# Router stage of a graph-attention and mixture-of-experts layer: second gates one group later, first gates at the head of a round, roots and statistics by group

### Which function is being tuned?

```python
# x = x + graph attention (layernorm(x)); then, on layernorm(x):
mu = jnp.mean(x, axis=-1, keepdims=True)
var = jnp.mean(jnp.square(x - mu), axis=-1, keepdims=True)
xn = (x - mu) * jax.lax.rsqrt(var + EPS) * gamma + beta
logits = jnp.einsum('bsd,de->bse', xn, Wr) + br
top_vals, top_idx = jax.lax.top_k(logits, K)          # K = 2 of E = 8
w = jax.nn.softmax(top_vals, axis=-1)
# y = sum over the two experts of w * expert(xn); 8192 tokens of 256 values
```

### What was edited?

In ScalarE's list the roots of the two chunks of a group are taken together in the even round, the first gates stand at the head of an odd round, and the second gates of a group come one group (two rounds) later; the tail after the loop holds three second gates. In VectorE's list the statistics of both chunks of a group are taken in the even round. The lists of GpSimd, TensorE and the DMA queue are as they were.

```diff
             for i in range(NC + 2):
-                if i < NC:
-                    root(i)
+                if i >= 2 * GROUP + 1 and i % GROUP == 1:
+                    first_gates((i - 2 * GROUP - 1) // GROUP)
+                if i % GROUP == 0:
+                    for c in range(i, min(i + GROUP, NC)):
+                        root(c)
                 if i >= 2:
                     turned(i - 2)
                     scored(i - 2)
                 if i >= 3:
                     read(i - 3)
-                if i >= 2 * GROUP + 1 and i % GROUP == 1:
-                    first_gates((i - 2 * GROUP - 1) // GROUP)
-                if i >= 3 * GROUP + 1 and i % GROUP == 1:
-                    second_gates((i - 3 * GROUP - 1) // GROUP)
+                if i >= 4 * GROUP + 1 and i % GROUP == 1:
+                    second_gates((i - 4 * GROUP - 1) // GROUP)
             read(NC - 1)
             first_gates(NG - 1)
-            for g in range(NG - 2, NG):
+            for g in range(NG - 3, NG):
                 second_gates(g)
...
             for c in range(NC):
-                measure(c)
+                if c % GROUP == 0:
+                    for n in range(c, c + GROUP):
+                        measure(n)
                 if c:
                     normalise(c - 1)
                 if c >= 2 * GROUP and c % GROUP == 0:
```

### What does the profiler show before the change?

How to read it: one execution, slowest core, us unless ns; L and a number is a source line. 1 busy time by engine, 2 the same in 40 slices (tenths; PEclk the granted TensorE clock), 3 DMA queues, 4 the chain that set the end, 5 groups by cost and what they waited for, 6 DMA issues and landing times. The chain is left out here.

```text
span 2939.5 us, 101694 instructions
## 1 busy us (share of the span) xinstructions
PE 2630.0 (89%) x44926; PEld 2473.2 (84%) x44926; DVE 2504.3 (85%) x3205; ACT 2423.1 (82%) x3931; POOL 560.3 (19%) x458
## 2 busy tenths in 40 slices
PE   7869999999999999999999999999965509999997
PEld 3669999999999999999999999999952208888886
DVE  6989989999999999989999999999964417777775
ACT  6499999999999999999999999999943305566554
POOL 0000000000000000000000000000003663656565
PEclk9989999999999999999999999999986659999999
DMA  6858667675766667666575666662222347877863
GB/s 148 108 102 159 90 92 89 82 85 76 96 78 80 82 83 95 72 82 81 80 96 67 89 81 83 80 87 37 46 62 91 111 153 179 179 177 176 182 163 86
DMA packets 416092, 300.13 MB, mean 102 GB/s; under 512 B 306428, under 2 KB 376452, under 8 KB 407108
## 3 DMA queue, kind: packets, MB, share of 16 engines
q0 software_dynamic: 43200, 109.24, 31.6%
q1 hardware_dynamic: 372452, 184.39, 29.8%
HBM read 385.01 MB, written 129.30 MB: 175 GB/s over the span
## 5 line engine op out<-in xcount | busy, mean ns | idle before, releaser
L687 ACT ACTIVATE g_step<-src,dsharp 128x512 fp8e4<-128x512 f32 x3072 | 1895.2, 713 | 11.9 <-PE g_acc L844 10.4
L844 PE MATMUL g_acc<-V,g_B 128*128 128x130 f16 (+1 forms) x20480 | 1009.1, 210 | 65.9 <-DVE g_B L751 39.6
L844 PEld LDWEIGHTS g_acc<-V,g_B 128*128 128x128 fp8e4 x20480 | 973.4, 97 | 76.7 <-issue 76.3
L844 PE MATMUL g_acc<-V,g_step 128*128 128x130 f16 (+1 forms) x20480 | 1003.3, 209 | 20.7 <-issue 20.3
L844 PEld LDWEIGHTS g_acc<-V,g_step 128*128 128x128 fp8e4 x20480 | 969.8, 97 | 23.4 <-issue 23.1
L751 DVE TENSOR_TENSOR g_B<-g_step,g_A 128x2048 uint32<-128x2048 uint32 x256 | 584.3, 2283 | 17.0 <-ACT g_A L698 7.3
L757 DVE TENSOR_TENSOR g_step<-g_B,g_A 128x2048 uint32<-128x2048 uint32 x256 | 584.3, 2282 | 1.1
L730 DVE TENSOR_SCALAR g_step<-src,ndst 128x512 fp8e4<-128x512 f32 x1024 | 427.0, 478 | 30.5 <-PE g_acc L844 28.9
L59 POOL DMA_DIRECT2D adj_scratch<-in_adj x128 | 116.7, 913 | 1740.7 <-DVE g_B L751 1671.5
L1400 POOL DMA_INDIRECT out<-e_y,e_rows x156 | 294.3, 1886 | 218.6 <-ACT e_y L1437 162.9
L741 DVE TENSOR_SCALAR g_A<-raw 128x2048 fp8e4<-128x2048 fp8e5 x224 | 272.6, 1217 | 0.0
(11 more groups left out here) (173 smaller groups left out, 1857.3 us busy)
## 6 DMA issues: line engine op xcount, KB each, us to landing
adj_scratch<-in_adj POOLq DMA_DIRECT2D x128, 512.0 KB, 8.8
e_rows<-slot_scratch SPq DMA_DIRECT2D x39, 516.0 KB, 4.1
e_w1raw<-in_L_ffn_W SPq DMA_DIRECT2D x39, 512.0 KB, 5.2
e_w2raw<-in_L_ffn_W SPq DMA_DIRECT2D x39, 512.0 KB, 4.4
src<-src_scratch SPq DMA_DIRECT2D x16, 1024.0 KB, 11.3
p_xin<-in_x SPq DMA_DIRECT2D x16, 512.0 KB, 3.4
out<-g_sums POOLq DMA_DIRECT2D x16, 512.0 KB, 11.6
r_xs<-out SPq DMA_DIRECT2D x16, 512.0 KB, 4.2
```

Source lines behind the costliest of these rows:

```text
L687: last = nc.scalar.activation(step[Q % SETS][:, h, jj, :], src[c % 2][:, h, :], ACT.Sigmoid, bias=dsharp[:, QT * q + jj, h:h + 1], scale=S ...
L844: last = nc.tensor.matmul(acc[:, bank, at:at + hi - lo], mask[:, h, jj, t * P:(t + 1) * P], rows[:, lo:hi], start=(q == 0 and jj == 0 and ...
```

### How long did it take before?

| | us |
|---|---|
| median of 3 runs | 2937.03 |
| profiled execution | 2941.23 |
| its span | 2939.5 |
| router stage, about | 2186 to 2421 |
| of it TensorE matmul busy | 89.3 |
| of it VectorE busy | 91.7 |
| of it ScalarE busy | 56.2 |
| of it GpSimd busy | 125.8 |

### What did the forecast say?

GpSimd's in-order row scatters were taken to bound the router stage and so the kernel's end. 2937.0 + 10.2 (eight more scatters) - 1.3 (table load saved) = 2945.9 us; predicted 2946 us, range 2941 to 2950 us.

### Did it help?

Run time stayed within half a per cent, up by 0.29%.

The changed kernel takes 2946.16 us (median, 2944.65 to 2949.88), the kernel before, timed beside it, 2937.84 us (2936.48 to 2941.02): ratio 1.0029, 95% interval 1.0018 to 1.0040, so 8.3 us slower. The profiled execution's span is 2946.1 us, where it was 2939.5.

What follows compares the result with a forecast made beforehand.

Steps and rivals of the forecast that it cites:

- GpSimd's scatters set the end of the router stage: Router stage, about 2186 to 2421 us: GpSimd's 128 in-order row scatters set its end; delaying the last delays the kernel one for one.
- Eight more scatters at 1.28 us, 10.2 us: GpSimd after ScalarE's round 15: 64 scatters left where 56 were, eight more at 1.28 us each, costing 10.2 us.
- the 1.3 us credit: ScalarE, round 15: the gate releasing GpSimd's last scatters needs no 1.28 us table load in front, saving 1.3 us.
- earlier first gates give little: GpSimd in the router stage: after earlier first gates it still waits for a second gate nearly a round later; little gain.
- the rounds stay at 23.8 us: Router rounds: VectorE's serial loop keeps 23.8 us per group; measuring two chunks together moves 1.9 us of work, removes none.
- The rival by which shorter rounds would bring the time to 2935 us: Router rounds shorten, GpSimd's 3.7 us waits vanish in three groups, 11 us, giving about 2935 us; chance of faster 0.03.
- 64 scatters are left because GpSimd's order stands as it was: GpSimd after round 15: with its order unchanged, second choices of group 3 remain to be done, so 64 scatters instead of 56.

### Why was the prediction right?

The main cause of the 8.3 us (2937.84 to 2946.16 us, ratio 1.0029, 1.0018 to 1.0040): the second gates, made one group later, leave GpSimd with 64 of its 128 row scatters still to issue when round 15 of ScalarE's list ends, where it had 56; from then on GpSimd never waits. From the end of its last pause to the start of the next stage GpSimd took 75.9 us before and 85.9 us after. With the second gates alone put back the kernel took 2937.05 us beside 2938.6 us for the kernel before; with the late second gates as the only change to the kernel before it took 2948.79 us.

- That GpSimd's scatters set the end of the router stage, and that a delay there reaches the end one for one: held. The profiled spans end 518.7 us (before) and 519.2 us (after) after GpSimd's first instruction in the expert stage, and between 517.6 and 519.0 us after it in the four further kernels that were measured, while that instruction itself came between 2411.5 and 2446.2 us.
- Eight more scatters at 1.28 us, 10.2 us: held. They show as one longer pause, the third, 13.42 us where it was 3.69; the pauses within the stage add up to 38.3 us where they were 27.9, 10.4 more. The pause is early in the stage but is never made up, since the gates come every 23.9 us and a batch of 16 scatters takes only about 20.0: GpSimd is done before the next gate and waits for it. With the second gates two groups late the pause was 37.17 us, 80 scatters were left and the kernel took 2967.89 us: 29.3 us over the kernel before, for 24 scatters more, which at 1.28 us are 30.7, or 29.4 with the 1.3 us credit below.
- The credit of 1.3 us for a table load no longer in front of the releasing gate: within the round it is there. From the start of the score copy to the start of the releasing gate in round 15 ScalarE took 2343.92 - 2341.86 = 2.06 us before and 2340.03 - 2339.37 = 0.66 us after, 1.40 less. In the total it wasn't resolved: late second gates without it gave a ratio of 1.0039 (1.0028 to 1.0051) against 1.0029 (1.0018 to 1.0040) with it. Nor do single traces resolve it: GpSimd resumed in round 15 at 161.76 us from the start of the stage before and 159.60 after, but at 159.85 in the kernel with late second gates alone, which keeps the table load. The Trainium skill, "ScalarE: Activation LUTs", section "What ACT_TABLE_LOAD costs", gives about 1283 ns for the load and about 1380 ns more for a drain, 2.66 us for a switch. The trace agrees on the load (1.28 us) and shows no further gap: the read before it ends at 2342.61, the load stands at 2342.63 and the gate starts at 2343.92, so the measured 1.3 us decides.
- That earlier first gates give little: held. GpSimd still paused, 13.42 us and then about 4 us in each group, for a second gate. With the second gates put back and the first gates left early, its pauses from the third on were 3.5 to 3.9 us (3.7 before).
- That the rounds stay at 23.8 us: held to 0.1 us (23.9 between resumes). VectorE's waits for the scores and for the positions stayed at up to 6.4 and 5.7 us (6.2 and 6.0 before), and in one turn of its loop the half from placement to choice grew from 11.4 to 13.5 us while the other fell from 12.5 to 10.4: taking two chunks' statistics together moved work inside a serial loop and removed none. The rival by which shorter rounds would bring the time to 2935 us fell with this. The grouping with the early first gates, without the late second gates, came to a ratio of 0.9994 (0.9984 to 1.0004).
- One step was argued too narrowly: that 64 scatters are left because GpSimd's order stands as it was. With its second choices moved one group later in its list as well the kernel took 2947.86 us, and 64 scatters were again left. What counts is how many scatters have their gate when the pacing rounds end.

The sum, 2937.0 + 10.2 - 1.3 = 2945.9 us, was met at 2946.16 us. As a difference it said 8.9 us, and 8.3 were measured. The kernel before alone had medians of 2937.03, 2937.84 and 2938.6 us in three sets of executions, so the nearness to a few tenths is luck. The forecast put 0.15 on less than 0.2%; the measured 0.29% lies beyond, but the interval begins at 0.18%.

### What carries over to other kernels?

Where an engine at the end of a pipeline is paced by the rounds of others and then drains its list, count the work it has left when the last pacing round ends, and price a reordering by that count. Here moving the release of one kind of work one group (two rounds) later left 8 scatters more, 10 us, however short the waits look afterwards, and two groups later left 24 more. Making the first gates and the statistics earlier gave nothing that could be told from zero (0.9994), which fits VectorE's serial loop setting the pace of the rounds.

### What did the runs show that was not expected?

- The second group of lateness costs twice the first: 8 and then 16 scatters. The prediction has nothing on this; it was worked out before that kernel ran, and the run bore it out (2967.89 us). Before, the last pause stood ahead of a group's first scatters; one group late it stands ahead of a second batch that comes earlier in the list by 8, and each further group moves it by a whole round of 16 (56, 64, 80 scatters left).
- The profile's releaser was wrong by one engine in the changed kernel: it named slots that ended 0.37 us before the resume, while the gate ended 0.78 us before it, as the gate does in the kernel before (0.80). Where GpSimd really waited for slots in round 15 it took 0.77 us from the slots' end to the scatter: with the second gates put back (2335.55 to 2336.32) and with GpSimd's list shifted too (2342.97 to 2343.74). At the first scatter of the changed kernel it took 1.03 us (2221.87 to 2222.90).
- The start of the router stage moves by itself: ScalarE's first table load in it stood between 2183.41 and 2190.95 us in the six traces, though the kernels don't differ in the stages ahead of it. A single execution can't tell a gain of a few us at the router's end; the count of scatters and the pauses can.
